# State-space stage: GpSimd forms six of the 32 input products in place of four

## The chip, the cores and the metric

The kernel runs on one core of one Trainium2 chip. The metric is the device time of one execution in microseconds (us); it is the time that the core needs from the first to the last instruction and what lies around it. Engines are named TensorE (PE), VectorE (DVE), ScalarE (ACT), GpSimd (POOL) and SyncE (SP), which issues most DMAs. A difference of less than about 0.2% can't be told from no change here.

## The reference, cut to what matters

The model is a chain of several stages (state-space layers, convolution with attention, graph attention, a mixture of experts, and so on). The change touches the first, a stack of 12 state-space layers over 8 images of 1024 positions and 64 channels, each scanned forward and backward with 16 states:

```python
def _ssm(x, dbc_w, dtp_w, dtp_b, A_log, Dp):
    A = -jnp.exp(A_log)
    dbc = jnp.einsum('bld,ed->ble', x, dbc_w)
    delta, Bm, Cm = jnp.split(dbc, [DT_RANK, DT_RANK + D_STATE], axis=-1)
    delta = jax.nn.softplus(jnp.einsum('blr,dr->bld', delta, dtp_w) + dtp_b)
    dA = jnp.exp(delta[..., None] * A)
    dBu = delta[..., None] * Bm[:, :, None, :] * x[..., None]
    def step(h, inputs):
        dA_t, dBu_t, C_t = inputs
        h = dA_t * h + dBu_t
        y = jnp.einsum('bdn,bn->bd', h, C_t)
        return (h, y)
    ...
    return y + x * Dp
def _block(x, p):
    ...
    xf = softplus(xp @ cfw.T + cfb); x1 = _ssm(xf, ...)
    xb = softplus(xp[:, ::-1, :] @ cbw.T + cbb); x2 = _ssm(xb, ...)[:, ::-1, :]
    return x1 * z + x2 * z + skip
```

For each state n the decay `dA`, the input `dBu` and the output factor `C` are arrays of [channels, positions]; the recurrence over positions is independent for each state and channel.

## The kernel before, in words

**Tiling.** Two images stand side by side on the 128 partitions (2 x 64 channels), so a tile is 128x1024. There are 4 pairs of images and 12 layers, so `ssm_stage` runs 48 turns. A turn has 32 steps: k = 0 to 15 are the 16 states of the forward scan, 16 to 31 those of the backward scan. What the next turn needs before its step 0 (normalisation, projections, `u`, `delta`, `dx`) is prepared during steps 9 to 31 of the running turn.

**One step.** For step k these works are done, each on its own engine, each written in the order of its engine by hand:

- ScalarE writes the decay `dA[k % 4]` as exp(delta * A) (line 455, in `decay`), three steps ahead of the scan.
- TensorE copies the B row of state n to all partitions: two matmuls of `sel` with `Bpart` into the PSUM tile `B_ps[k % 2]` (line 302, in `copies`).
- VectorE multiplies `B_ps` by `dx` in place (line 616, `input_part`), and then scans: h = decay * h + input along the 1024 positions, into `hst[k % 4]` (line 630, `scan`).
- SyncE fetches the C row, copied to all partitions from DRAM by two DMAs, into `Cb[k % 4]` (line 167, `fetch`), as soon as the output product four steps before is done.
- GpSimd multiplies h by that row into `hC[k % 4]` (line 535, `output_part`, the output product). It needs scan k, and the scan k + 4 needs it, since four tiles of h go round.
- TensorE adds `hC` to the sum `y_ps` by two matmuls with a unit matrix (line 308, `add_y`), three steps behind: at its position k it writes the B copy of step k + 1 first, then adds the product of step k - 3, and then does what `prepare_backward` and `prepare_next` put at k. TensorE takes these in order: a B copy stands behind all that an earlier position waits for.

**The steps aside.** In the steps of `ASIDE` the work is split otherwise. SyncE fetches the B row as it does the C rows, into the tile `drive` (line 174, `fetch_aside`, issued at its position k - 6, right after the fetch at k - 7); GpSimd multiplies that tile by `dx` in place (line 541, `input_aside`, after the output product of step k - 4); ScalarE writes the decay into the free PSUM tile `B_ps[k % 2]` (line 460, at its position k - 1, ahead of what it prepares there). VectorE then only scans, from `B_ps` and `drive`, and TensorE writes no copy. Before the change these are steps 5, 13, 21 and 29.

**What GpSimd does besides.** In the order of its stream: after the output product of step 3 the update of x by the turn before (line 579), at 4 `delta[1]`, at 6 `dx[1]`, at 12 the normalisation `xc<-xc,sq` (line 562), at 20 `u[0]` and at 22 `u[1]` (line 527), at 24 `delta[0]`, at 26 `dx[0]`. Within one position the output product comes first, then `input_aside`, then this preparing work. So there are 32 + 4 + 8 = 44 operations on 128x1024 tiles in a turn.

**Who waits for u[0].** TensorE's position 21 adds the output product of step 18 and then forms `w_dt * u[0]` (line 207); position 22 begins with the B copy of step 23:

```python
elif k == 21:
    after_act("cb_relu", t)
    after_pool("u0", t)
    product(w_dt[:, :], u[0])
```

After step 2 of the next turn VectorE forms the gate (line 636, `gz<-z,y_ps`), once in a turn; it marks the turns in the trace.

Of the kernel before, what the change touches and what calls it, by code (L numbers as in the profile page):

```python
# [2 lines left out]
P = 128  # L3
B, C, H, W = 8, 64, 32, 32
L = H * W
# [46 lines left out]
def ssm_stage(nc, x_in, params, consts, selectors, c_rows, x_sb):  # L52
# [11 lines left out]
    ALU, ACT = mybir.AluOpType, mybir.ActivationFunctionType  # L64
    TURNS = LAYERS * PAIRS
    STEPS = 2 * NST
    ASIDE = (5, 13, 21, 29)
    DEEP = 4
    PE_SHIFT, SHIFT, LATE = 3, 4, 3

# [9 lines left out]
    def aside(turn, k):  # L80

        return turn * len(ASIDE) + sum(m < k for m in ASIDE)

    pool_s = Steps("xhat u0 u1 delta0 dx0 delta1 dx1")

    with ExitStack() as ctx:
        def sb(name, shape, dt=fp32):
            return ctx.enter_context(nc.sbuf_tensor(name, shape, dt))

        def sem(name):  # L90
            return ctx.enter_context(nc.semaphore(name))
# [16 lines left out]
        Bpart = [sb(f"Bpart_{d}", [96, L], bf16) for d in range(2)]  # L108
        digit = sb("digit", [96, L], bf16)
        BCrow = some("BCrow", [4 * NST, L])  # L110
        drive = sb("drive", [P, L])
        dA, hst, hC, Cb = (some(n, [P, L], DEEP) for n in ("dA", "h", "hC", "Cb"))

        pp = ctx.enter_context(nc.psum_tensor("pp", [P, L], fp32))
# [7 lines left out]
        c_stored = [sem(f"c_stored{i}") for i in range(2)]  # L122
        c_here = [sem(f"c_here{i}") for i in range(DEEP)]
        gated, updated, sel_set = sem("gated"), sem("updated"), sem("sel_set")
        aside_here, aside_decay, aside_dbu = sem("aside_here"), sem("aside_decay"), sem("aside_dbu")

        halves = [slice(0, HALF), slice(HALF, L)]

# [9 lines left out]
        def dir_of(k):  # L138

            return (k % STEPS) // NST, k % NST  # L140

        def at(it, j):

# [2 lines left out]
        with nc.Block() as block:  # L146
            @block.sync
            def _(sp):
                sp.dma_start(x_sb[:, :, :], x_in).then_inc(loaded, 16)
                sp.dma_start(con[:, :], consts).then_inc(loaded, 16)  # L150
                for half in range(2):
                    sp.dma_start(soft[half][0:96, :], selectors[:, half * L:(half + 1) * L]).then_inc(loaded, 16)
                sp.dma_start(par[:, :], params[0, :, :]).then_inc(par_loaded, 16)

                def store_rows(d, t):

                    sp.wait_ge(act_done, act_s.after(f"C_copy{d}", t))
                    sp.dma_start(c_rows[d, :, :], BCrow[d][:, :]).then_inc(c_stored[d], 16)

                def fetch(k, t):  # L160

                    d, n = dir_of(k)
                    if n == 0:
                        sp.wait_ge(c_stored[d], t * 16 + 16)
                    for i in range(2):
                        row = c_rows[d, (2 + i) * NST + n:(2 + i) * NST + n + 1, :].broadcast_to([C, L])
                        sp.dma_start(Cb[k % DEEP][i * C:(i + 1) * C, :], row).then_inc(c_here[k % DEEP], 16)

                def fetch_aside(k):

                    d, n = dir_of(k)
                    for i in range(2):
                        row = c_rows[d, i * NST + n:i * NST + n + 1, :].broadcast_to([C, L])
                        sp.dma_start(drive[i * C:(i + 1) * C, :], row).then_inc(aside_here, 16)

                def turn(t, last_turn):

                    for k in range(STEPS):
                        if k == 9:
                            store_rows(1, t)  # L180
                            if not last_turn:
                                sp.wait_ge(pe_done, pe_s.after("D1", t) - 1)
                                sp.dma_start(par[:, :], params[bass.ds((t + 1) // PAIRS, 1), :, :].rearrange("o p w -> (o p) w")
                                             ).then_inc(par_loaded, 16)
                        if k == 27 and not last_turn:
                            store_rows(0, t + 1)
                        if (k + 6) % STEPS in ASIDE and not (last_turn and k + 6 >= STEPS):
                            sp.wait_ge(scanned, t * STEPS + k - 1)
                            fetch_aside((k + 6) % STEPS)
                        if k + DEEP >= STEPS and last_turn:  # L190
                            continue
                        sp.wait_ge(prod_ready, t * STEPS + k + 1)
                        fetch((k + DEEP) % STEPS, t + (k + DEEP) // STEPS)

                store_rows(0, 0)
                for k in range(DEEP):
                    fetch(k, 0)
                fetch_aside(ASIDE[0])
                with sp.Fori(0, TURNS - 1) as it:
                    turn(it, False)  # L200
                turn(TURNS - 1, True)
# [307 lines left out]
            def _(pool):  # L509
                G = nc.gpsimd  # L510
# [26 lines left out]
                def input_aside(t, k):  # L537

                    own(f"dx{dir_of(k)[0]}", t)
                    pool.wait_ge(aside_here, aside(t, k) * 32 + 32)  # L540
                    G.tensor_tensor(drive[:, :], dx[dir_of(k)[0]][:, :], drive[:, :], ALU.mult).then_inc(aside_dbu, 1)  # L541

                def prepare_backward(t, k):
                    if k == 4:
# [64 lines left out]
            @block.vector  # L609
            def _(dve):  # L610
                V = nc.vector

                def input_part(t, k):

                    dve.wait_ge(b_ready, inside((t, k)) + 1)
                    V.tensor_tensor(B_ps[k % 2][:, :], dx[dir_of(k)[0]][:, :], B_ps[k % 2][:, :], ALU.mult).then_inc(dbu_ready, 1)  # L616

                def scan(t, k, s, first=False):
                    step = (1, -1)[dir_of(k)[0]]
                    decayed, driven = dA[k % DEEP], B_ps[k % 2]  # L620
                    if k in ASIDE:
                        decayed, driven = B_ps[k % 2], drive
                        dve.wait_ge(aside_dbu, aside(t, k) + 1)
                        dve.wait_ge(aside_decay, aside(t, k) + 1)
                    else:
                        dve.wait_ge(dbu_ready, inside((t, k)) + 1)
                        dve.wait_ge(decay_ready, inside((t, k)) + 1)
                    if not first:
                        dve.wait_ge(prod_ready, s - DEEP + 1)
                    V.tensor_tensor_scan(hst[k % DEEP][:, ::step], decayed[:, ::step], driven[:, ::step],  # L630
                                         0.0, ALU.mult, ALU.add).then_inc(scanned, 1)

                def gate(t):
                    dve.wait_ge(y_added, (t + 1) * STEPS)
                    dve.wait_ge(updated, t + 1)
                    V.tensor_tensor(gz[:, :], z[:, :], y_ps[:, :], ALU.mult).then_inc(gated, 1)  # L636

                def position(it, j, last_turn):

                    t, k = at(it, j)  # L640
                    s = it * STEPS + j
                    scan(t, k, s, first=j < SHIFT)
                    if not (last_turn and k == STEPS - 1) and k + 1 not in ASIDE:
                        if k == NST - 1:
                            dve.wait_ge(pool_done, pool_s.after("dx1", t))
                        elif k == STEPS - 1:
                            dve.wait_ge(pool_done, pool_s.after("dx0", t + 1))
                        input_part(*((t, k + 1) if k + 1 < STEPS else (t + 1, 0)))

                dve.wait_ge(loaded, 64)  # L650
                V.memset(start[:, 3:4], 0.0).then_inc(gated, 1)
                dve.wait_ge(pool_done, pool_s.after("dx0", 0))
                input_part(0, 0)
                for j in range(SHIFT):
                    position(0, j, False)
                with dve.Fori(0, TURNS - 1) as it:
                    for j in range(SHIFT, SHIFT + STEPS):
                        position(it, j, False)
                        if j == STEPS + LATE - 1:
                            gate(it)  # L660
                for j in range(SHIFT, STEPS):
                    position(TURNS - 1, j, True)
                gate(TURNS - 1)
# [1758 lines left out]
def graph_stage(nc, att_rows, feat, tables, experts, tnT_sb, y_all, x, found):  # L2422
# [17 lines left out]
    with ExitStack() as outer:  # L2440
# [451 lines left out]
        with ExitStack() as ctx:  # L2892
# [12 lines left out]
            back = sb("back", [P, ROW_O])  # L2905
            ps = ctx.enter_context(nc.psum_tensor("k_ps", [P, HALF], fp32))
            ps2 = ctx.enter_context(nc.psum_tensor("k_ps2", [P, HALF], fp32))
            loaded, link, pe_done, exp_done, out_done = sem("loaded"), sem("link"), sem("pe"), sem("exp"), sem("out")

            with nc.Block() as block:  # L2910
                WIDE, EXPS, SHIFTED, LAST = 4, 12, 19, 22

                @block.sync
                def _(sp):
                    sp.dma_start(con[:, :], x["consts"]).then_inc(loaded, 16)
                    sp.dma_start(whole_run[:, :], x["first"][:, ECOLS - 2:ECOLS]).then_inc(loaded, 16)
                    sp.wait_ge(link, LAST)
                    sp.dma_start(carry_tbl, back[:, :]).then_inc(out_done, 16)
                    sp.wait_ge(out_done, 16)

                @block.tensor
                def _(pe):
# [463 lines left out]
```

## Time and profile before

| | us |
|---|---|
| median of 3 runs | 10232.95 |
| lowest and highest run | 10220.48, 10233.31 |
| the profiled execution | 10221.47 |
| its span, first to last instruction | 10219.7 |

| engine | busy us, share of the span |
|---|---|
| PE | 8073.3 (79%) |
| DVE | 7633.6 (75%) |
| POOL | 6829.2 (67%) |
| ACT | 5138.6 (50%) |

The page also cuts the span into 40 slices of 255 us. The state-space stage is the stretch from slice 3 to slice 23: there DVE and POOL are both at nine tenths of the slice or more, PE at eight, ACT at six, and PE's granted clock is at nine tenths or more of full speed. The first two slices sort edges and load; everything after slice 24 belongs to other stages.

### The profile page before, as it was taken

The numbers are of one execution on the slowest core, as the hardware profiler recorded it, in microseconds if no ns is written. First come the engines' busy times: TensorE is split into PE (matmuls) and PEld (weight loads), VectorE is DVE, ScalarE is ACT, GpSimd is POOL, SyncE is SP. The second block draws the span as 40 slices with busy tenths as digits, with TensorE's granted clock in tenths as the row PEclk, the third lists the DMA queues.
The fourth block names the chain that finished last, engine by engine and source line by source line (L and its number), as shares of the span: only waits on it lengthen the run. The fifth ranks groups of instructions, "written<-read, shape, count | busy, mean of one in ns | idle before, by whom it ended". The sixth has DMA issues, their size and how long they took to land. (4 is left out here: it accounts for less than half of the span.)

```text
span 10219.7 us, 112146 instructions
## 1 busy us (share of the span) xinstructions
PE 8073.3 (79%) x34375; PEld 3937.8 (39%) x34375; DVE 7633.6 (75%) x6810; ACT 5138.6 (50%) x6133; POOL 6829.2 (67%) x3866
## 2 busy tenths in 40 slices
PE   0158888888888888888888879799749999985769
PEld 0123333333333333333333333233237777753522
DVE  8769999999999999999999953477735655534144
ACT  0046666666666666666666623367615554421123
POOL 0059999999999999999999963300067777761047
PEclk9679999999999999999999988699969999965579
DMA  0057677677767766666676740000032222210022
GB/s 10 0 138 182 175 179 180 178 178 177 180 175 178 181 177 177 180 177 177 177 181 175 178 87 1 11 1 1 1 35 29 27 29 27 27 17 5 0 71 89
DMA packets 385896, 1064.96 MB, mean 104 GB/s; under 512 B 106434, under 2 KB 129602, under 8 KB 383378
## 3 DMA queue, kind: packets, MB, share of 16 engines
q1 hardware_dynamic: 338482, 1044.16, 39.8%
q0 software_dynamic: 47136, 17.04, 3.8%
q8 instruction: 181, 2.97, 0.1%
q14 instruction: 97, 0.79, 0.0%
HBM read 995.98 MB, written 63.50 MB: 104 GB/s over the span
## 5 line engine op out<-in xcount | busy, mean ns | idle before, releaser
L535 POOL TENSOR_TENSOR hC<-h,Cb 128x1024 f32<-128x1024 f32 x1536 | 3600.9, 2357 | 434.6 <-DVE h L630 413.7
L630 DVE TENSOR_TENSOR_SCAN h<-dA,B_ps 128x1024 f32<-128x1024 f32 x1344 | 3073.1, 2287 | 156.4
L308 PE MATMUL y_ps<-hC,con 128*128 128x512 f32 x6144 | 2969.9, 606 | 80.5 <-DVE gz L636 80.3
L455 ACT ACTIVATE dA<-delta,negA 128x1024 f32<-128x1024 f32 x1344 | 1535.3, 1145 | 1204.6 <-DVE h L630 1200.3
L616 DVE TENSOR_TENSOR B_ps<-dx,B_ps 128x1024 f32<-128x1024 f32 x1344 | 1623.9, 1208 | 166.3 <-PE B_ps L302 166.3
L308 PEld LDWEIGHTS y_ps<-hC,con 128*128 128x128 f32 x6144 | 1186.2, 194 | 1145.5 <-issue 943.2
L2626 POOL DMA_INDIRECT g_got<-scratch_node,g_idx x1152 | 1143.6, 993 | 359.8 <-issue 350.7
L302 PE MATMUL B_ps<-Bpart,sel 96*128 96x512 bf16 x2688 | 828.6, 390 | 648.0 <-DVE h L630 645.7
L2676 PE MATMUL g_pick<-g_third,g_hot 128*128 128x256 bf16 x10752 | 1260.9, 274 | 0.0
L2676 PEld LDWEIGHTS g_pick<-g_third,g_hot 128*128 128x128 bf16 x10752 | 1020.2, 98 | 203.8 <-issue 81.9
L2722 ACT ACTIVATE g_hot<-g_fill 128x512 bf16<-128x512 f32 x896 | 485.8, 594 | 653.2 <-PE g_fill L2659 651.5
L302 PEld LDWEIGHTS B_ps<-Bpart,sel 96*128 96x128 bf16 x2688 | 209.7, 99 | 1527.0 <-DVE h L630 1235.0
L2787 DVE COPY_PREDICATED g_pick<-g_bits,g_pick 128x512 f32<-128x512 int32 (+3 forms) x896 | 369.1, 412 | 539.6 <-PE g_pick L2676 515.3
L1387 ACT ACTIVATE g_both<-g_ab 128x1024 f32<-128x1024 f32 x512 | 497.1, 1023 | 212.6 <-PE g_ab L1309 212.0
L2478 POOL MEMSET r_ad<- 128x4 f32 x1 | 0.1, 102 | 885.6 <-POOLq L1512 885.6
L1309 PE MATMUL g_ab<-g_query,g_key 32*128 32x512 f32 x2048 | 494.4, 633 | 10.7 <-ACT g_both L1387 9.7
L1445 DVE TENSOR_REDUCE g_mrow<-g_top 128x1 f32<-128x1024 f32 x256 | 313.4, 1224 | 233.0 <-PE g_top L1337 223.9
L541 POOL TENSOR_TENSOR drive<-dx,drive 128x1024 f32<-128x1024 f32 x192 | 452.9, 2359 | 0.6 <-DMA drive<-scratch_c_rows 0.6
L630 DVE TENSOR_TENSOR_SCAN h<-B_ps,drive 128x1024 f32<-128x1024 f32 x192 | 434.9, 2265 | 0.0
L368 ACT ACTIVATE soft<-pp,par 128x1024 f32<-128x1024 f32 x192 | 212.8, 1108 | 413.1 <-PE pp L207 413.1
L2172 PE MATMUL o_ps<-o_con,o_key 128*128 128x128 f32 x224 | 50.5, 419 | 451.1 <-DVE o_key L2225 369.8
L592 POOL MEMSET start<- 128x1 f32 x1 | 0.1, 98 | 576.8 <-DMA soft<-in_selectors 576.8
(493 smaller groups left out, 11652.4 us busy)
## 6 DMA issues: line engine op xcount, KB each, us to landing
Cb<-scratch_c_rows SPq DMA_DIRECT2D x3072, 256.0 KB, 4.1
drive<-scratch_c_rows SPq DMA_DIRECT2D x384, 256.0 KB, 5.2
eb_share<-scratch_gate_rows SPq DMA_DIRECT2D x128, 256.0 KB, 3.5
scratch_c_rows<-BCrow SPq DMA_DIRECT2D x96, 256.0 KB, 4.0
scratch_edge<-g_out SPq DMA_DIRECT2D x64, 384.0 KB, 2.3
par<-in_ssm SPq DMA_DIRECT2D x48, 395.5 KB, 5.3
g_got<-scratch_node,g_idx POOLq DMA_INDIRECT x1152
scratch_place<-s_zero SPq DMA_DIRECT2D x4, 1024.0 KB, 11.1
```

Source lines behind the costliest of these rows:

```text
L302: last = nc.tensor.matmul(B_ps[k % 2][:, hs], sel[:, n, :], Bpart[d][:, hs], start=True, stop=True)
L308: last = nc.tensor.matmul(y_ps[:, hs], con[:, K_ID:K_ID + P], hC[k % DEEP][:, hs], start=(k == 0), stop=(k == STEPS - 1))
L455: A(dA[k % DEEP][:, :], delta[d][:, :], ACT.Exp, scale=negA[:, n:n + 1]).then_inc(decay_ready, 1)
L535: G.tensor_tensor(hC[k % DEEP][:, :], hst[k % DEEP][:, :], Cb[k % DEEP][:, :], ALU.mult).then_inc(prod_ready, 1)
L541: G.tensor_tensor(drive[:, :], dx[dir_of(k)[0]][:, :], drive[:, :], ALU.mult).then_inc(aside_dbu, 1)
L616: V.tensor_tensor(B_ps[k % 2][:, :], dx[dir_of(k)[0]][:, :], B_ps[k % 2][:, :], ALU.mult).then_inc(dbu_ready, 1)
L630: V.tensor_tensor_scan(hst[k % DEEP][:, ::step], decayed[:, ::step], driven[:, ::step], 0.0, ALU.mult, ALU.add).then_inc(scanned, 1)
L1309: last = M(pair_ps[h][:, halves[branch]], key[p % 3][rows, j * P:(j + 1) * P], query[p % 3][rows, halves[half]], start=True, stop=True)
L1387: A(both[g % 2][:, h, :, :].rearrange("p a t -> p (a t)"), pair_ps[h][:, :], ACT.Exp).then_inc(exped, 1)
L2626: nc.gpsimd.indirect_dma_start(out=got[g][:, j, :], out_offset=None, in_=node_tbl, in_offset=Off(ap=idx[b % 2][:, at + j:at + j + 1], axis ...
L2676: last = nc.tensor.matmul(to, ones[:, q, v, k, :], third[part][:, v * RESTS:(v + 1) * RESTS, :].rearrange("p r f -> p (r f)"), start=(v == ...
L2722: A(hot[unit_no(c, u) % 2][:, q, half * 2:half * 2 + 2, :, :].rearrange("p v k e -> p (v k e)"), full("match", (c, u), half, q)[:, :], ACT ...
```

## The change

It does three things. `ASIDE` becomes 4, 9, 14, 19, 24, 29: six steps of a turn go by GpSimd, five apart, and 4 follows 29 after seven. The tile `drive` becomes two tiles that are used in turn, each with its own semaphore for the fetched rows; the place of the step within `ASIDE` picks the tile. And in another stage (`graph_stage`, once in an execution) one DMA signals `loaded` in place of a semaphore of its own, so that the count of semaphores stays.

```diff
-    ASIDE = (5, 13, 21, 29)
+    ASIDE = (4, 9, 14, 19, 24, 29)
...
-        drive = sb("drive", [P, L])
+        drive = some("drive", [P, L])
...
+        def drive_of(k):
+            return drive[ASIDE.index(k) % 2]
...
-                        sp.dma_start(drive[i * C:(i + 1) * C, :], row).then_inc(aside_here, 16)
+                        sp.dma_start(drive_of(k)[i * C:(i + 1) * C, :], row).then_inc(aside_here[ASIDE.index(k) % 2], 16)
...
-                    pool.wait_ge(aside_here, aside(t, k) * 32 + 32)
-                    G.tensor_tensor(drive[:, :], dx[dir_of(k)[0]][:, :], drive[:, :], ALU.mult).then_inc(aside_dbu, 1)
+                    pool.wait_ge(aside_here[ASIDE.index(k) % 2], (t * (len(ASIDE) // 2) + ASIDE.index(k) // 2) * 32 + 32)
+                    G.tensor_tensor(drive_of(k)[:, :], dx[dir_of(k)[0]][:, :], drive_of(k)[:, :], ALU.mult).then_inc(aside_dbu, 1)
...
                     if k in ASIDE:
-                        decayed, driven = B_ps[k % 2], drive
+                        decayed, driven = B_ps[k % 2], drive_of(k)
...
-                    sp.dma_start(carry_tbl, back[:, :]).then_inc(out_done, 16)
-                    sp.wait_ge(out_done, 16)
+                    sp.dma_start(carry_tbl, back[:, :]).then_inc(loaded, 16)
+                    sp.wait_ge(loaded, 48)
```

The first place is GpSimd's stream, steps 17 to 20 of the kernel before. `hC` is an output product, `drive` the input product of a step aside, `u_0` what TensorE's position 21 waits for; the REGISTER_ALU and ISA rows are waits.

```order
L541 TENSOR_TENSOR drive<-dx_1,drive 128x1024
L531 REGISTER_ALU
L532 ISA
L535 TENSOR_TENSOR hC_2<-h_2,Cb_2 128x1024
L531 REGISTER_ALU
L532 ISA
L535 TENSOR_TENSOR hC_3<-h_3,Cb_3 128x1024
L531 REGISTER_ALU
L532 ISA
L535 TENSOR_TENSOR hC_0<-h_0,Cb_0 128x1024
L513 REGISTER_ALU
L527 TENSOR_TENSOR u_0<-relu_0,soft_0 128x1024
```

The same engine after the change, steps 19 and 20 (the lines stand four higher).

```order
L539 TENSOR_TENSOR hC_3<-h_3,Cb_3 128x1024
L535 REGISTER_ALU
L536 ISA
L539 TENSOR_TENSOR hC_0<-h_0,Cb_0 128x1024
L544 ISA
L545 TENSOR_TENSOR drive_0<-dx_1,drive_0 128x1024
L517 REGISTER_ALU
L531 TENSOR_TENSOR u_0<-relu_0,soft_0 128x1024
```

Before, the product of step 21 stands three output products ahead of `u_0`; now that of step 24 stands right ahead of it, in the same position.

The second place is SyncE's queue after the change, from the B row of step 19 (`drive_1`, at the head of position 13) to that of step 24 (`drive_0`, at the head of position 18); `Cb` are C rows, fetched one position after the other.

```order
L177 DMA drive_1<-scratch_c_rows 64x1024 x2
L195 REGISTER_ALU
L170 DMA Cb_1<-scratch_c_rows 64x1024 x2
L195 REGISTER_ALU
L170 DMA Cb_2<-scratch_c_rows 64x1024 x2
L195 REGISTER_ALU
L170 DMA Cb_3<-scratch_c_rows 64x1024 x2
L195 REGISTER_ALU
L170 DMA Cb_0<-scratch_c_rows 64x1024 x2
L195 REGISTER_ALU
L170 DMA Cb_1<-scratch_c_rows 64x1024 x2
L177 DMA drive_0<-scratch_c_rows 64x1024 x2
```

Before, one such fetch stands in the queue every eight steps, into one tile; now one stands there every five, and they take turns between the tiles.

## Rows read from the trace of the kernel before

**Rows 1.** Gates in 46 full turns: op xcount: ns min/median/max, first and last start us.

```profile
L636 DVE TENSOR_TENSOR gz<-z,y_ps x47: 1210/1210/1212, 745.7 to 5861.7; 128x1024 f32<-128x1024 f32 x47
```

**Rows 2.** DVE's groups in those turns: xcount | busy us, mean ns | idle before us, releaser.

```profile
L616 DVE TENSOR_TENSOR B_ps<-dx,B_ps 128x1024 f32<-128x1024 f32 x1286 | 1553.8, 1208 | 117.4 <-PE B_ps L302 117.4
```

**Rows 3.** POOL's groups in those turns, output products and products of steps aside.

```profile
L535 POOL TENSOR_TENSOR hC<-h,Cb 128x1024 f32<-128x1024 f32 x1469 | 3443.9, 2358 | 400.5 <-DVE h L630 381.0 <-PE y_ps L308 9.3 <-issue 7.2
L541 POOL TENSOR_TENSOR drive<-dx,drive 128x1024 f32<-128x1024 f32 x184 | 434.1, 2359 | 0.0
```

**Rows 4.** Timeline of DVE around the gate, scans 3 to 6: start us, us, operation.

```profile
3080.46 1.21 DVE L616 TENSOR_TENSOR B_ps<-dx,B_ps 128x1024 f32<-128x1024 f32 x1
...
3082.70 2.28 DVE L630 TENSOR_TENSOR_SCAN h<-dA,B_ps 128x1024 f32<-128x1024 f32 x1
3084.90 1.21 DVE L616 TENSOR_TENSOR B_ps<-dx,B_ps 128x1024 f32<-128x1024 f32 x1
3086.23 2.29 DVE L630 TENSOR_TENSOR_SCAN h<-dA,B_ps 128x1024 f32<-128x1024 f32 x1
3088.44 2.27 DVE L630 TENSOR_TENSOR_SCAN h<-B_ps,drive 128x1024 f32<-128x1024 f32 x1
...
3091.95 2.29 DVE L630 TENSOR_TENSOR_SCAN h<-dA,B_ps 128x1024 f32<-128x1024 f32 x1
```

**Rows 5.** Timeline of POOL, step 20 of one turn.

```profile
2808.86 2.37 POOL L535 TENSOR_TENSOR hC<-h,Cb 128x1024 f32<-128x1024 f32 x1 [1.17 <-DVE h L630]
2811.18 2.36 POOL L527 TENSOR_TENSOR u<-relu,soft 128x1024 f32<-128x1024 f32 x1
```

**Rows 6.** Timeline of PE, position 21 in that turn and in another.

```profile
2813.60 1.98 PE L207 MATMUL pp<-u,w_dt 128*128 128x512 f32 x4 [2.62 <-POOL u L527]
...
1145.82 3.29 PE L207 MATMUL pp<-u,w_dt 128*128 128x512 f32 x4 [2.62 <-POOL u L527]
```

**Rows 7.** Timeline of DVE, scan 20 and step 23 of the first turn, 23 of the other.

```profile
2806.30 2.29 DVE L630 TENSOR_TENSOR_SCAN h<-dA,B_ps 128x1024 f32<-128x1024 f32 x1
...
2816.05 1.23 DVE L616 TENSOR_TENSOR B_ps<-dx,B_ps 128x1024 f32<-128x1024 f32 x1 [1.75 <-PE B_ps L302]
2817.40 2.29 DVE L630 TENSOR_TENSOR_SCAN h<-dA,B_ps 128x1024 f32<-128x1024 f32 x1
...
1149.97 1.23 DVE L616 TENSOR_TENSOR B_ps<-dx,B_ps 128x1024 f32<-128x1024 f32 x1 [3.44 <-PE B_ps L302]
1151.32 2.29 DVE L630 TENSOR_TENSOR_SCAN h<-dA,B_ps 128x1024 f32<-128x1024 f32 x1
```

**Rows 8.** Stretch of the second turn: busy us by engine, granted clock, DMA share, GB/s.

```profile
1145.80:1149.20 3.40, 3.38 (x5) 1.26 (x6) 0.73 (x1) 0.05 (x1) 3.40 (x2) 0.58 0.27 64
```

**Rows 9.** Timeline of POOL, eight operations without idle time from step 4 on.

```profile
3090.03 2.35 POOL L535 TENSOR_TENSOR hC<-h,Cb 128x1024 f32<-128x1024 f32 x1
...
3099.30 2.34 POOL L550 TENSOR_TENSOR dx<-delta,u 128x1024 f32<-128x1024 f32 x1
...
3108.53 2.37 POOL L541 TENSOR_TENSOR drive<-dx,drive 128x1024 f32<-128x1024 f32 x1
```

**Rows 10.** Timeline of POOL, the normalisation of step 12 and output products 13 to 15.

```profile
3006.66 2.35 POOL L562 TENSOR_TENSOR xc<-xc,sq 128x1024 f32<-128x1024 f32 x1
3008.98 7.00 POOL L535 TENSOR_TENSOR hC<-h,Cb 128x1024 f32<-128x1024 f32 x3
```

**Rows 11.** Timeline of SP, the fetches after output product 14.

```profile
3013.67 1.08 SPq L167 DMA_DIRECT2D Cb<-scratch_c_rows  x2
3014.80 1.24 SPq L174 DMA_DIRECT2D drive<-scratch_c_rows  x2
```

**Rows 12.** The tile drive: issue to landing, in all and for that pair.

```profile
DMA to landing us min/median/max: 4.5/5.2/8.0
...
DMA to landing us min/median/max: 4.9/5.2/5.4
```

**Rows 13.** Timeline of ACT, the operation that waits for the normalisation.

```profile
3009.05 1.24 ACT L428 ACTIVATE xc<-xc,par 128x1024 f32<-128x1024 f32 x1 [0.94 <-POOL xc L562]
```

More of the change, by code:

```diff
@@ L124, in ssm_stage @@
         gated, updated, sel_set = sem("gated"), sem("updated"), sem("sel_set")
-        aside_here, aside_decay, aside_dbu = sem("aside_here"), sem("aside_decay"), sem("aside_dbu")
+        aside_here, aside_decay, aside_dbu = [sem(f"aside_here{i}") for i in range(2)], sem("aside_decay"), sem("aside_dbu")
         halves = [slice(0, HALF), slice(HALF, L)]
@@ L197, in _ @@
                     fetch(k, 0)
-                fetch_aside(ASIDE[0])
+                for k in ASIDE[:1]:
+                    fetch_aside(k)
                 with sp.Fori(0, TURNS - 1) as it:
@@ L2907, in graph_stage @@
             ps2 = ctx.enter_context(nc.psum_tensor("k_ps2", [P, HALF], fp32))
-            loaded, link, pe_done, exp_done, out_done = sem("loaded"), sem("link"), sem("pe"), sem("exp"), sem("out")
+            loaded, link, pe_done, exp_done = sem("loaded"), sem("link"), sem("pe"), sem("exp")
             with nc.Block() as block:
```

## The prediction, made before the changed kernel ran

> **What bounds the kernel now.** I looked first at the page's slices, for the stage in which the change lies: VectorE and GpSimd are both near full there, so neither totals nor shares tell which of them sets the pace. The gates give the length of a turn: (5861.7 - 745.7) / 46 = 111.22 us [rows 1]. The groups of those turns give who waits for whom: VectorE is idle in one place alone, 117.4 us in 46 turns or 2.55 us in a turn, for TensorE's B copy [rows 2], while GpSimd waits 381.0 us, or 8.3 us in a turn, for VectorE's scans [rows 3]. So VectorE sets the pace, with one hole in each turn.
>
> The timeline gives VectorE's steps [rows 4]: scan to scan 3.53 us where an input product lies between, 2.21 into a step aside, 3.51 out of it, and the gate adds 3082.70 - 3080.46 - 1.33 = 0.91. A turn of before is 24 x 3.53 + 4 x (2.21 + 3.51) + 0.91 = 108.5, and the hole makes it 111.2.
>
> The hole is at step 23. Output product 20 waits for its scan, `u[0]` follows at 2811.18 [rows 5], TensorE's product of `u[0]` starts 2.42 later, after 2.62 idle [rows 6], the B copy of step 23 stands behind it, and scan 23 starts at 2817.40 [rows 7], 6.22 after the start of `u[0]`. In the other turn shown that product takes 3.29 in place of 1.98 at a granted clock of 0.58 (a mixture of the full 2.4 GHz and the half of it, 1.2) [rows 8], VectorE is idle for 3.44 in place of 1.75, and scan 23 comes 1151.32 - 1145.82 + 2.42 = 7.92 after `u[0]` [rows 7]. The mean hole, 2.55, is 0.80 over that of the first turn, so the mean distance from `u[0]` to scan 23 is 7.02.
>
> **What the change does to VectorE.** Two input products a turn go, each worth 2 x 3.53 - 2.21 - 3.51 = 1.34. VectorE alone would need 20 x 3.53 + 6 x 5.72 + 0.91 = 105.8 a turn, 2.7 less. TensorE also loses two pairs of copies, and ScalarE's decays only change their target tile. These cost nothing: both have idle time beside them, as GpSimd's and VectorE's waits above name neither ScalarE nor, outside the hole, TensorE for more than 9.3 us in all.
>
> **What it does to GpSimd.** Its operations follow one another every (3108.53 - 3090.03) / 8 = 2.31 us [rows 9]; I use 2.315, since a sum over many is wanted, and 0.145 for the small operation ahead of the update. With 46 operations in place of 44 it needs 46 x 2.315 + 0.15 = 106.6 a turn, already 0.8 over VectorE. More counts the order. Put scan 3 at 0. GpSimd has caught up with VectorE by then (below), so output product 3 starts at 2.55, the distance from a scan's start to its product's where the product waited (2808.86 - 2806.30, step 20 [rows 5, 7]). From it to `u[0]` the new order has 18 output products (3 to 20) and eight others: the update, `delta[1]`, `dx[1]`, the normalisation, and the products of steps 9, 14, 19 and 24. These are 26 x 2.315 + 0.145 = 60.3, and `u[0]` starts at 62.9 if GpSimd never waits. Does VectorE keep it fed? Scan k starts at, product k could start 2.55 later, and GpSimd reaches it at:
>
> - k = 4: scan 2.2, possible 4.8, reached 7.3
> - k = 8: 16.3, 18.9, 23.5
> - k = 12: 29.1, 31.6, 35.1
> - k = 16: 41.9, 44.4, 49.0
> - k = 20: 54.6, 57.2, 58.3
>
> It is GpSimd that is late at each. Before, at k = 20, it was reached at 2.55 + 23 x 2.315 + 0.15 = 55.9 and possible only at 59.9: the same stretch was VectorE's. That is the heart of the change: the stretch from step 3 to `u[0]` passes from VectorE to GpSimd, and the product of step 24, in front of `u[0]`, lies wholly on the path.
>
> **The rest of the turn.** From scan 23 to scan 3 of the next turn VectorE has two steps aside (24, 29): 8 x 3.53 + 2 x 5.72 + 0.91 = 40.6. GpSimd has 20 operations from `u[0]` to output product 2 of the next turn, ending 48.6 after `u[0]` started, while scan 3 comes 7 + 40.6 after it and its product 2.55 later, at 50.2 or more: caught up. So one turn is 40.6 + 2.55 + 60.3 + (waits in GpSimd's stretch) + (distance from `u[0]` to scan 23).
>
> **Waits in GpSimd's stretch.** A B row is asked for after output product k - 7. From the start of that product (3008.98 + 2.31 = 3011.29) it is 2.38 to the C row's DMAs, 1.13 more to the B row's, 0.64 to the second of them [rows 10, 11], and 5.4 to its landing [rows 12]: 9.55. For steps 14 and 24 only output products lie between, four operations or 9.26, so GpSimd waits 0.3. In this stretch SyncE issues every 2.3 us in place of 3.5, so I take 0.35 each, 0.7 in a turn. For steps 9, 19, 29 another operation lies between and covers it; what covers that of 4 is GpSimd's own wait for VectorE. The bounds are the row's ends, 4.5 (no wait) and 8.0 (2.9 each), the second far from that pair; for the range I take up to 1 each.
>
> The Trainium skill ("SBUF — State Buffer", section The DMA setup-cost knee) gives a transfer about 2 us plus its bytes at 436 GB/s, by which one of 256 KB would take an estimated 2.6 us. No fetch here landed in less than 4.5 [rows 12]; by the skill's figure the 0.7 would be nothing and the forecast below 33 us less.
>
> **From u[0] to scan 23.** Before, 7.02 in the mean, between 6.22 and 7.92. TensorE's idle time ahead of the product grows. Its last work there is adding output product 18, done about 4.3 after that product starts or, by the wait of the copy of step 22 for scan 20, at about 59.2; its product of `u[0]` starts at 62.9 + 0.7 + 2.4 = 66.0. That is 7 us of idle time in place of 2.62. After the short one the clock was already lowered in turns like the second shown, and a longer one can only make that likelier: I take 7.6, with 7.02 and 7.92 as bounds.
>
> The Trainium skill ("TensorE: Matmul & The Clock Gate", section HAM oscillation — how this bites in real kernels) says that where TensorE's work is short against its waits, each new piece of work starts at the lower clock. The second turn shown agrees (0.58), the first doesn't. By that rule alone the distance would be 7.9 and the forecast 14 us more.
>
> **TensorE and ScalarE elsewhere.** The nearest thing to a new wait: the normalisation comes 15 operations after product 3, at 37.8, ScalarE starts 2.39 later and takes 1.24 [rows 10, 13], TensorE's projection 1.7, and from the start of a copy to its scan 2.0 (6.22 - 2.42 - 1.8): scan 17 could start at 45.1 and would by VectorE at 45.4. If it is late by 0.5 nothing follows, since GpSimd is 1.1 or more behind up to step 20. I take 0. The decay of step 24 stands on ScalarE behind what waits for the product of `u[0]`, and by the same count ends just ahead of scan 24; 0 too.
>
> The DMA's semaphore in the other stage is used once: 0.
>
> **The sum.** 40.6 + 2.55 + 60.3 + 0.7 + 7.6 = 111.8 in place of 111.22: 0.6 more a turn, and 28 us over 47 turns with a hole. The last turn has no hole and is VectorE's: 2.7 less. In all +25 us: the profiled execution's 10221.5 would be 10246.5. It lies 11.5 below the median of the runs shown, so on their scale 10233 + 25 = 10258, slower by 0.25%.
>
> **The rivals.**
> - **A: the waits vanish.** The B rows land in time (4.5, the row's least) and the clock falls no oftener than before: 40.6 + 2.55 + 60.3 + 7.0 = 110.5, 0.7 less a turn, -36 us: 10197, faster. It decides where the B row lands in under 5.1 and the distance stays at 7.0. For it speaks that the DMAs' share leaves room; against it TensorE's longer idle time. 0.10.
> - **B: waits of 0.7, but the clock as before.** 40.6 + 2.55 + 60.3 + 0.7 + 7.0 = 111.2: 0 a turn, -3 us: 10230. Against it again the 7 us. 0.18.
> - **C: the change does what it says.** VectorE keeps the pace, with a hole as before: 105.8 + 2.55 = 108.4, -135 us: 10098. It needs GpSimd to reach product 20 early, against the count of 26 operations. 0.04.
> - **D: the fetches are late.** GpSimd's closer rhythm crowds the queue, each of the two waits is 1, and the clock is always low: 113.4 a turn, +100 us: 10333. 0.12.
> - **The forecast**, 0.56. Its own range: waits of 0.3 to 1.1 and distances of 7.3 to 7.9 make 111.1 to 112.4, 10225 to 10290.
>
> **How the numbers follow.** From a measured difference of 0.2% (20 us, about what can be told from no change) the forecast's case is slower in about two thirds of its 0.56: 0.38, with D 0.50. Same: its other third 0.18 and B 0.18, 0.36. Faster: A and C, 0.14. The range leaves out D, C and half of A: 10205 to 10295.
>
> **What would show it.** In the profile after: turns of 111.8 by the gates; GpSimd's idle time near 5 us a turn in place of 8.7, some of it now put down to the DMAs of `drive` at steps 14 and 24; VectorE's hole, still one place, near 111.8 - 105.8 = 6 us, in front of the input product of step 23; TensorE idle for about 7 us ahead of the product of `u[0]`, which takes over 3 us in most turns. The forecast is wrong if GpSimd waits for scans between steps 4 and 20, or if VectorE has holes elsewhere.

## The result, and the profile after

The changed kernel takes 10305.44 us (median of 4 runs, 10295.09 to 10327.67) against 10232.19 for the kernel before: a ratio of 1.0077, 95% interval 1.0059 to 1.0095. It is slower by 73 us. The forecast was slower by 25 with a range up to 10295: the side was right, the size a third of the measured, and the time lies outside the range.

The profiled execution took 10327.67 (span 10325.9), 106 us over that of before. The gates, in 46 full turns of the kernel after (op xcount: ns min/median/max, first and last start us), answer [rows 1]:

```profile
L640 DVE TENSOR_TENSOR gz<-z,y_ps x47: 1208/1209/1212, 747.3 to 5940.1; 128x1024 f32<-128x1024 f32 x47
```

A turn is now (5940.1 - 747.3) / 46 = 112.89 us in place of 111.22. That is 77 us over 46 turns. The other 29 us of this pair of profiles lie nearly all behind the last of these gates, mostly in other stages: from it to the end of the span it is 4358.0 before and 4385.8 here. The experiments below, whose other stages are those of one of these two kernels, have anything from 4353.6 to 4384.8 there, so I don't count those 29 for the change. Turns tell of the stage alone, medians of the whole kernel. The profiled execution of the kernel after is the highest of its four runs.

The groups of VectorE and GpSimd in those turns (count | busy us, mean ns | idle before us, releasers) answer [rows 2, 3]:

```profile
L620 DVE TENSOR_TENSOR B_ps<-dx,B_ps 128x1024 f32<-128x1024 f32 x1196 | 1446.3, 1209 | 306.1 <-PE B_ps L306 305.5
L634 DVE TENSOR_TENSOR_SCAN h<-B_ps,drive 128x1024 f32<-128x1024 f32 x276 | 626.0, 2268 | 4.2 <-ACT B_ps L464 3.0 <-POOL drive L545 0.2
...
L539 POOL TENSOR_TENSOR hC<-h,Cb 128x1024 f32<-128x1024 f32 x1473 | 3445.8, 2360 | 244.4 <-DVE h L634 228.8 <-PE y_ps L312 5.6 <-issue 4.5
L545 POOL TENSOR_TENSOR drive<-dx,drive 128x1024 f32<-128x1024 f32 x277 | 654.1, 2361 | 28.8 <-DMA drive<-scratch_c_rows 27.6
```

VectorE has 90 input products fewer, as it should, but is idle for 305.5 us where it was 117.4, all of it for TensorE's B copies. GpSimd waits less for scans (228.8 in place of 381.0), and 27.6 us for the new fetches. No operation became longer: VectorE's scans from `dA` take 2287 ns in the mean in both kernels and its input products 1208 and 1209, GpSimd's output products 2358 and 2360. So it isn't that the two engines slow each other down; the loss is in waits.

One turn shows the path. GpSimd at step 20, TensorE at position 21, VectorE at step 23 (start us, us, operation, idle time and its releaser) answer [rows 5 to 7]:

```profile
2841.85 2.35 POOL L545 TENSOR_TENSOR drive<-dx,drive 128x1024 f32<-128x1024 f32 x1 [0.47 <-DMA drive<-scratch_c_rows]
2844.16 2.34 POOL L531 TENSOR_TENSOR u<-relu,soft 128x1024 f32<-128x1024 f32 x1
```

```profile
2846.55 3.78 PE L211 MATMUL pp<-u,w_dt 128*128 128x512 f32 x4 [6.30 <-POOL u L531]
2850.13 0.97 PE L306 MATMUL B_ps<-Bpart,sel 96*128 96x512 bf16 x2
```

```profile
2851.14 1.23 DVE L620 TENSOR_TENSOR B_ps<-dx,B_ps 128x1024 f32<-128x1024 f32 x1 [6.51 <-PE B_ps L306]
2852.49 2.29 DVE L634 TENSOR_TENSOR_SCAN h<-dA,B_ps 128x1024 f32<-128x1024 f32 x1
2854.73 2.29 DVE L634 TENSOR_TENSOR_SCAN h<-B_ps,drive 128x1024 f32<-128x1024 f32 x1
```

The product of step 24 stands in front of `u[0]` and waits 0.47 for its row; TensorE is idle for 6.30 before its product, which takes 3.78, more than in the longer turn of before (3.29); VectorE waits 6.51. Over the 46 turns the idle time lies between 4.61 and 6.51, 5.68 in the mean (before: 2.62 in every turn), and the product takes 3.29 to 3.78, 3.70 in the mean (before: 1.98 to 3.56, 2.56 in the mean). The stretch of TensorE's product and copy in the same turn (busy us by engine, granted clock, DMA share, GB/s) answers [rows 8]:

```profile
2846.50:2851.10 4.60, 4.55 (x7) 1.98 (x8) 0.00 (x0) 0.73 (x1) 4.60 (x3) 0.52 0.23 74
```

The granted clock is 0.52: nearly the whole stretch lies at the lower level, 1.2 GHz.

### The profile page after: what moved, and what is told of

Its sections match the earlier page's. It is cut to its first block and busy times, and to the rows that moved or that the text cites. A ratio compares the mean times of both kernels' runs of the same rounds, so it can differ in the third digit from the quotient of the medians.

```text
span 10325.9 us, 111956 instructions
## 1 busy us (share of the span) xinstructions
PE 8143.6 (79%) x34183; PEld 3980.3 (39%) x34183; DVE 7527.4 (73%) x6714; ACT 5140.3 (50%) x6133; POOL 7049.8 (68%) x3962
## 5 line engine op out<-in xcount | busy, mean ns | idle before, releaser
L312 PE MATMUL y_ps<-hC,con 128*128 128x512 f32 x6144 | 3000.0, 614 | 170.0 <-DVE gz L640 149.9
L634 DVE TENSOR_TENSOR_SCAN h<-dA,B_ps 128x1024 f32<-128x1024 f32 x1248 | 2853.7, 2287 | 144.3
L459 ACT ACTIVATE dA<-delta,negA 128x1024 f32<-128x1024 f32 x1248 | 1430.3, 1146 | 1368.0 <-DVE h L634 1362.2
L620 DVE TENSOR_TENSOR B_ps<-dx,B_ps 128x1024 f32<-128x1024 f32 x1248 | 1509.2, 1209 | 361.2 <-PE B_ps L306 360.6
L306 PE MATMUL B_ps<-Bpart,sel 96*128 96x512 bf16 x2496 | 785.0, 397 | 358.5 <-DVE h L634 350.5
L545 POOL TENSOR_TENSOR drive<-dx,drive 128x1024 f32<-128x1024 f32 x288 | 680.0, 2361 | 37.8 <-DMA drive<-scratch_c_rows 36.5
L634 DVE TENSOR_TENSOR_SCAN h<-B_ps,drive 128x1024 f32<-128x1024 f32 x288 | 653.2, 2268 | 4.4 <-ACT B_ps L464 3.0
L211 PE MATMUL pp<-u,w_dt 128*128 128x512 f32 x384 | 269.5, 841 | 269.0 <-POOL u L531 266.8
```

The source lines that it names most:

```text
L306: last = nc.tensor.matmul(B_ps[k % 2][:, hs], sel[:, n, :], Bpart[d][:, hs], start=True, stop=True)
L312: last = nc.tensor.matmul(y_ps[:, hs], con[:, K_ID:K_ID + P], hC[k % DEEP][:, hs], start=(k == 0), stop=(k == STEPS - 1))
L459: A(dA[k % DEEP][:, :], delta[d][:, :], ACT.Exp, scale=negA[:, n:n + 1]).then_inc(decay_ready, 1)
L545: G.tensor_tensor(drive_of(k)[:, :], dx[dir_of(k)[0]][:, :], drive_of(k)[:, :], ALU.mult).then_inc(aside_dbu, 1)
```

## The experiments

Every ratio is against runs of the kernel before on the same chip. "Turn" is from the gates. Means, smallest and largest values of a distance are of the 46 full turns of the trace. Differences in us between two changed kernels compare medians measured beside different runs of the kernel before (whose medians are 10232.19 to 10242.96), so they are good to some 10 to 20 us; for smaller ones the turns are the better evidence.

### The tiles alone

```diff
-    ASIDE = (4, 9, 14, 19, 24, 29)
+    ASIDE = (5, 13, 21, 29)
```

> The changed kernel with the steps of before (5, 13, 21, 29): only the two tiles, their semaphores and the other stage's semaphore are left of the change. Order theory (the loss comes from the product of step 24 standing ahead of u[0] and from GpSimd's stretch of 26 operations) and load theory (the loss comes from two more products and fetches in a turn, wherever they stand): both 10232 within 15 us, turn 111.2. If the tiles or semaphores themselves cost something: 10250 or more.

10230.32 against 10233.43, ratio 0.9997 (0.9987 to 1.0007), turn (5864.2 - 745.6) / 46 = 111.27. The two tiles, their semaphores and the other stage's semaphore cost nothing that can be measured. So the loss comes from which steps are aside.

### No more work, but a product in front of u[0]

```diff
-    ASIDE = (4, 9, 14, 19, 24, 29)
+    ASIDE = (5, 13, 24, 29)
```

> The changed kernel with four steps aside, 5, 13, 24, 29: no more work than before on any engine, but the product of step 24 in front of u[0]. Order theory: u[0] starts 2.3 us later against scan 20, and scan 23 is 15.1 us after scan 20 in place of 11.9, less 1.3 since step 21 is no longer aside in that stretch but 24 is behind it: turn 113.1, about 10320. Load theory: as before, 10232 within 15 us.

10352.66, ratio 1.0108 (1.0091 to 1.0125). Its gates, as above:

```profile
L640 DVE TENSOR_TENSOR gz<-z,y_ps x47: 1210/1210/1211, 746.4 to 5978.9; 128x1024 f32<-128x1024 f32 x47
```

That is 113.75 a turn, with four steps aside, as before, and slower than with six. The load theory falls: one product moved by three steps costs 2.5 us a turn. The order theory had 113.1 and reckoned with the longest distance of before, 7.9, from `u[0]` to scan 23; it is 8.14 in the mean here, and the two steps behind scan 23 are 0.36 longer than it had them (2.36 and 3.71 in place of 2.20 and 3.51).

### u[0] first

```diff
-                    if k + 4 in ASIDE:
+                    if k + 4 in ASIDE and k != 20:
                         input_aside(t, k + 4)
                     prepare_backward(t, k)
                     if not last_turn:
                         prepare_next(t + 1, k)
+                    if k == 20 and k + 4 in ASIDE:
+                        input_aside(t, k + 4)
```

> The changed kernel with u[0] formed ahead of the product of step 24 in GpSimd's position 20; all else and all work as changed. Order theory: 25 operations in place of 26 up to u[0], and no wait for the B row of 24 among them, 2.3 to 2.7 us less a turn: 10305 - 115 = 10190. Load theory: no change, 10305. Clock theory (the loss lies in the lower granted clock after the long idle time of TensorE): idle time is still above 4 us, so 10290 to 10305.

10149.00, ratio 0.9911 (0.9895 to 0.9928): 156 us less than the changed kernel, and faster than the kernel before, with all the work of the changed one. Its gates and VectorE's waits for the B copies in those turns (us in total, times, longest us):

```profile
L642 DVE TENSOR_TENSOR gz<-z,y_ps x47: 1207/1210/1211, 743.2 to 5778.9; 128x1024 f32<-128x1024 f32 x47
```

```profile
DVE B_ps L622 <- PE B_ps L306: 144.2, 83, 4.2
```

The turn is 109.47, 3.4 less. The expectation had 2.3 to 2.7, for the one operation and its wait, and 2.63 is what the stretch from product 3 to `u[0]` lost (58.64 in place of 61.27). The rest is the distance from `u[0]` to scan 23, 7.26 in place of 8.16: TensorE's idle time ahead of its product, expected above 4, is 3.01 in the mean, and the product takes 2.89 in place of 3.70. So the two causes are not independent: the position of the product lengthens the idle time, and a longer idle time goes with a lower clock. The next runs test whether it is the cause.

### TensorE's idle time filled

```diff
                         after_act("cb_relu", t)
+                        for hs in halves * 4:
+                            nc.tensor.matmul(pp[:, hs], con[:, K_ID:K_ID + P], xp[:, hs], start=True, stop=True)
                         after_pool("u0", t)
```

> The changed kernel with eight matmuls of 128x512 more on TensorE at its position 21, ahead of the wait for u[0] (they write the tile that the product of u[0] then overwrites, and take about 7 us). Clock theory: product and copy run at full clock, scan 23 comes 6.2 us after the start of u[0] in place of 8.2, 1.9 us less a turn: 10215. Order theory has this as its last term and expects the same; it expects GpSimd's stretch unchanged at 61.3. Load theory: 10305. If the added matmuls end behind u[0], less is gained.

10306.51, ratio 1.0067 (1.0051 to 1.0084): no gain. TensorE's timeline tells why:

```profile
2843.21 7.03 PE L284 MATMUL pp<-xp,con 128*128 128x512 f32 x16
2850.08 1.88 PE L211 MATMUL pp<-u,w_dt 128*128 128x512 f32 x4
```

The product takes 1.88 in place of 3.78, so the clock is full; but it starts about 1.8 late, because the added matmuls last longer than the idle time (7.03 against 5.68), and scan 23 still comes 7.95 after the start of `u[0]`. What the clock gave, the queue took. This run alone can't tell the theories apart, so I made the added work shorter (`halves * 3`):

> As the run with the added matmuls, with six in place of eight: in that run they took 7.03 us and ended 1.8 us after u[0] was done, so the wait was only replaced by them. Six take 5.2 us. Clock theory: scan 23 at 6.3 after the start of u[0] in place of 8.16, turn 111.1, 10305 - 85 = 10220. If the clock is not what makes this distance long: 10300.

10240.76, ratio 1.0011 (1.0002 to 1.0021), turn (5876.9 - 752.8) / 46 = 111.39. Scan 23 comes 6.29 after the start of `u[0]` in the mean, and between 6.19 and 6.48, as the clock theory says. The expected time was 10220, and the turn is 0.3 over the expected 111.1: product 3 to `u[0]` takes 61.46 and scan 23 to scan 3 takes 41.00, together 0.37 more than in the changed kernel (VectorE's holes at step 5, told of below, are 67 us here and 33 there). So some 65 us of the changed kernel's time are the low clock at this place, and the idle time is what brings it: with it filled, the product is at full clock in every turn. Part of that the kernel before pays too; the same there, with `halves * 1`:

> The kernel before with two matmuls of 128x512 more (1.7 us) at TensorE's position 21, in its idle time of 2.62. Clock theory: every turn is like the shorter ones, scan 23 at 6.2 after u[0] in place of 7.03 in the mean, 0.8 less a turn: 10232 - 38 = 10194. Otherwise 10232.

10202.42, ratio 0.9970 (0.9957 to 0.9982), turn (5828.5 - 745.5) / 46 = 110.50; the distance is 6.21 to 6.25 in every turn. TensorE's row of one turn, with 0.92 of idle time left:

```profile
2800.07 1.98 PE L207 MATMUL pp<-u,w_dt 128*128 128x512 f32 x4 [0.92 <-POOL u L529]
```

Work whose result is thrown away makes the kernel before faster by 0.3%, 31 us. The change's own share of the low clock is the difference of the two, 65 - 31 = 34 of its 73 us. Each of these has an interval of 10 us or more to either side, so "about half" is what can be said; the turns agree (1.50 less in one, 0.72 in the other, 36 us over 46 turns).

### The fetches one position earlier

```diff
-                        if (k + 6) % STEPS in ASIDE and not (last_turn and k + 6 >= STEPS):
+                        if (k + 6) % STEPS in ASIDE and k + 6 not in (14, 24) and not (last_turn and k + 6 >= STEPS):
                             sp.wait_ge(scanned, t * STEPS + k - 1)
                             fetch_aside((k + 6) % STEPS)
+                        if k + 7 in (14, 24):
+                            sp.wait_ge(scanned, t * STEPS + k - 1)
+                            fetch_aside(k + 7)
```

> The changed kernel with the B rows of steps 14 and 24 fetched one position earlier. GpSimd's waits for them, 0.8 us a turn with what else it waits for in that stretch, go to 0.1: 10305 - 30 = 10275. If the fetch then comes out of the same queue no earlier, or the C rows behind it become late: 10305 or more.

10286.39, ratio 1.0057 (1.0040 to 1.0075), 19 us less than the changed kernel, within the noise of the two. GpSimd's waits (us in total, times, longest us):

```profile
POOL hC L542 <- DVE h L637: 242.8, 177, 2.4
POOL hC L542 <- PE y_ps L315: 15.3, 9, 1.7
POOL hC L542 <- issue: 3.0, 17, 0.2
POOL drive L548 <- DMA drive<-scratch_c_rows: 0.2, 1, 0.2
```

The waits for the rows are gone, 27.6 to 0.2, but those for scans and for TensorE grow by 24. Of that 20 stand at steps 18 and 20 (9.6 us there in the changed kernel, 29.8 here), all of it in the 18 turns in which VectorE had waited at step 5 (below). The turn is (5931.3 - 750.3) / 46 = 112.63, 0.26 less.

### The copy of step 23 out of the queue

```diff
-                    elif k == 21:
+                    elif k == 22:
                         after_act("cb_relu", t)
                         after_pool("u0", t)
                         product(w_dt[:, :], u[0])
```

> The changed kernel with TensorE's product of u[0] at position 22 in place of 21, so that the copy of step 23 no longer stands behind it. If the copy alone makes the hole: it closes, GpSimd sets the pace, turn 107, about 10030. Queue theory with the next in line: ScalarE's decay of step 24 stands behind the same product (2.4 + 3.5 for the product, 2.1 for two activations, two decays, 10.4 after the start of u[0], about where scan 24 starts now, 10.5), so scan 23 comes early and scan 24 does not: 10290 to 10305.

10258.76, ratio 1.0021 (1.0011 to 1.0031). VectorE's waits (us in total, times, longest us):

```profile
DVE h L634 <- ACT B_ps L464: 177.7, 46, 6.2
DVE B_ps L620 <- PE B_ps L306: 67.2, 43, 2.9
```

The hole has moved by one step: scan 24 waits for ScalarE's decay, which stands behind the same product, 46 times, once in each turn. That is what the queue theory said, though it gains 47 us where I expected 15 at most: in the mean scan 24 comes 9.0 after `u[0]` in place of 10.5, since TensorE has done its copy and sum before it waits and idles less (1.97 in the mean, 3.26 at most), and its product takes 2.19 in place of 3.70. The same edit in the kernel before, where 24 is not aside:

> The kernel before with TensorE's product of u[0] at position 22 in place of 21. Queue theory: there is no step aside at 24 whose decay could be next in line, the copy of step 23 is free, VectorE has no hole left: turn 108.6, 10232 - 2.6 x 47 = 10110. If the next in line (the copy of step 24, behind that product now) binds: 10150 to 10230.

10115.12, ratio 0.9882 (0.9866 to 0.9899), turn (5740.7 - 741.8) / 46 = 108.67, all that is left of VectorE's waits in those turns:

```profile
DVE B_ps L616 <- PE B_ps L302: 4.6, 4, 1.2
```

One line moved closes, in the kernel before, the hole that the change had widened. The turn is VectorE's own work, reckoned as 108.5 in the prediction.

### Put together

> The changed kernel with u[0] ahead of the product of step 24, the B rows of 14 and 24 fetched one position earlier and four matmuls of 128x512 in TensorE's idle time. If the terms add: 41.0 + 2.6 + 58.1 + 6.3 = 108.0 a turn, 1.5 less than with u[0] first alone (10149): 10080. If VectorE's lateness takes the place of the waits: 10110.

10149.63, ratio 0.9912 (0.9896 to 0.9929), no better than `u[0]` first alone. Its turn is 109.20 where 108.0 was the sum of the terms. The terms don't add. With `u[0]` earlier the added matmuls (four) are again too long: `u[0]` starts at 2886.48 in the turn below, TensorE could take it 2.42 later, at 2888.90, and takes it at 2889.86.

```profile
2886.43 3.60 PE L287 MATMUL pp<-xp,con 128*128 128x512 f32 x8
2889.86 1.88 PE L214 MATMUL pp<-u,w_dt 128*128 128x512 f32 x4
```

And GpSimd waits 25.8 us for rows of `drive` after all, now that of step 4, whose cover (GpSimd's wait for VectorE) is gone.

> The changed kernel with u[0] ahead of the product of step 24, the earlier fetches, and the product of u[0] at TensorE's position 22. The hole is then at scan 24, behind ScalarE's decay, 9.0 after the start of u[0] as in the run with that product later: 58.1 + 2.6 + 9.0 + (41.0 - 2.3) = 108.4 a turn, 10100.

10136.83, ratio 0.9900 (0.9883 to 0.9916), against an expected 10100. The turn is 109.00 in place of 108.4. TensorE is now hardly ever idle ahead of the product of `u[0]` (0.02 in the mean) and takes it late, so scan 24 comes 9.36 after `u[0]` and not 9.0. ScalarE's decay and the scan that waits for it, in one turn:

```profile
2776.30 1.12 ACT L467 ACTIVATE B_ps<-delta,negA 128x1024 f32<-128x1024 f32 x1
```

```profile
2777.61 2.29 DVE L639 TENSOR_TENSOR_SCAN h<-B_ps,drive 128x1024 f32<-128x1024 f32 x1 [1.42 <-POOL hC L542]
```

The profile puts this wait down to GpSimd, but the output product that the scan needs, that of step 20, was done long before; the decay ends at 2777.42, just ahead of the scan. The stretch from product 3 to `u[0]` is 58.57 in place of 58.1, since GpSimd waits 21 us for scan 20 in the 46 turns.

Last, six steps aside with 26 in place of 24, so that none stands right ahead of `u[0]`, the later product of `u[0]`, and the row of 14 fetched one position earlier:

```diff
-    ASIDE = (4, 9, 14, 19, 24, 29)
+    ASIDE = (4, 9, 14, 19, 26, 29)
...
-                    elif k == 21:
+                    elif k == 22:
```

> Six steps aside, 4, 9, 14, 19, 26, 29 (26 in place of 24), the B row of 14 fetched one position earlier, and the product of u[0] at TensorE's position 22. Nothing aside stands ahead of u[0] or close behind it; the decay of step 26 comes 14 after u[0] by ScalarE's stream and scan 26 about 13.4. Queue theory: GpSimd's 46 operations, 106.6, are the bound, turn 107 to 108, 10035 to 10085. Load theory (six are too many wherever they stand): above 10232.

10095.58, ratio 0.9856 (0.9840 to 0.9873), the fastest of all. Turn (5715.6 - 743.1) / 46 = 108.10, and GpSimd's waits in those turns:

```profile
POOL hC L542 <- DVE h L637: 32.6, 50, 1.1
POOL drive L548 <- DMA drive<-scratch_c_rows: 24.2, 42, 2.1
POOL hC L542 <- issue: 1.2, 6, 0.2
```

58 us in 46 turns, 1.3 a turn: here GpSimd is the bound, and 106.6 of its own work and 1.3 of waits make 107.9 of the 108.1. The expectation ended at 10085. Over four steps aside with TensorE's line moved in the same way (10115) six gain 20 us, which is at the edge of what can be told from no change (ratios 0.9840 to 0.9873 and 0.9866 to 0.9899); the turns, 108.10 and 108.67, say the same, 26 us over 46. It is no more, since GpSimd fills up as VectorE empties.

## Why the prediction was right on the side and wrong on the size

The stage took 112.89 a turn where 111.8 was forecast, between the 112.4 that the forecast's own range ended with and the 113.4 of rival D. The means of 46 turns, term by term, as the prediction put them:

| term | forecast | measured | off |
|---|---|---|---|
| scan 23 to scan 3 | 40.6 | 40.82 | +0.22 |
| scan 3 to its product | 2.55 | 2.64 | +0.09 |
| GpSimd's 26 operations and waits | 60.3 + 0.7 | 61.27 | +0.27 |
| `u[0]` to scan 23 | 7.6 | 8.16 | +0.56 |

**From `u[0]` to scan 23: the term that failed.** It was mis-sized, and its bound most of all. I took the longest distance of before, 7.92, as the upper end. That was a case after 2.62 of idle time; after the idle time of the changed kernel, 4.61 to 6.51, the product runs at the lower clock from its start in most turns, and in the one shown the copy behind it too (3.78 and 0.97, at 0.52). In no turn of before does the product take more than 3.56. The measured turns lie between 7.60 and 8.42. A bound read from turns with the shorter wait was no bound for the longer one. It is 26 us of the 52 missing in the stage, and the range built on it was too narrow. The idle time itself was forecast as 7 and is 5.68 in the mean, so its size was not what made the term too small; that the clock falls because of it, the filled runs show (a distance of 6.29 with it filled, 8.16 without). Here the Trainium skill ("TensorE: Matmul & The Clock Gate", section HAM oscillation — how this bites in real kernels) says that where TensorE's work is short against its waits each new piece of it starts at the lower clock, and it was nearer than my value. The trace of the kernel after agrees for most turns: by the granted clock, the product of `u[0]` started at the lower level in 37 of the 46 turns, and in the other nine the clock fell during it. In the kernel before it started at full clock in all 46 turns and fell during the product in 27, so my words that the second turn shown agrees with the rule were too strong. The 7.9 that I had put on it came from a row of before and was too small as well.

**GpSimd's stretch: right in its work, 0.13 short in its waits.** 18 products and eight others, without waits, are 61.27 - 0.83 = 60.4 in the trace, against 60.3. That GpSimd sets the pace from step 3 to `u[0]` holds: it is idle there for 0.83 of 61.27, and with `u[0]` one operation earlier the stretch is 2.63 shorter. (The run with the product moved shows less: there GpSimd still waits for VectorE on the way to step 20, 6.1 us a turn where it is 3.8 before; what it shows is that a product right ahead of `u[0]` lies on the path whoever sets the pace.) The waits are 0.83 in place of 0.7: 27.6 us in 46 turns for the rows, 0.6 a turn, as forecast, and most of the rest, 9.6 us, for scans at steps 18 and 20. The prediction named waits for scans between steps 4 and 20 as a sign that it is wrong, and its table showed a distance of only 1.1 at step 20. They come from a place that it had excluded: VectorE's hole at step 5. There the copy of step 5 stands behind the sum that waits for the gate, and the sum runs at the lower clock in some turns. Before and after, one turn each:

```profile
3082.92 1.98 PE L308 MATMUL y_ps<-hC,con 128*128 128x512 f32 x4 [1.71 <-DVE gz L636]
```

```profile
748.66 3.47 PE L312 MATMUL y_ps<-hC,con 128*128 128x512 f32 x4 [3.19 <-DVE gz L640]
```

In 18 turns of the kernel after the sum or the product behind it is slow, the copy of step 5 comes late, and VectorE waits 32.8 us there in all. Those 18 have all but 0.1 of the 9.6 us that GpSimd then waits at 18 and 20. The longer idle time (3.19 in every turn in place of 1.71) doesn't explain the slow sums: before they were slow in more turns, 28. What the change did is to take step 5 out of the steps aside, so that a copy now stands behind them.

The rows of `drive` landed in 4.5 to 7.2 us after the change, 5.2 in the median, as before. "No fetch here landed in less than 4.5" holds for `drive` alone: C rows landed from 3.3 on, in both kernels. And the 436 GB/s that the prediction took from the Trainium skill ("SBUF — State Buffer", section The DMA setup-cost knee) stands there for all 16 ports and goes with transfers to 128 partitions, while each of these goes to 64; the 2.6 us were not worked out for such a transfer. They don't enter the sum.

**Scan 23 to scan 3.** The decay of step 24 was costed at 0, "just ahead of scan 24". ScalarE's stream in the turn shown has it at 2853.42 to 2854.54, and scan 24 starts at 2854.73, where 2854.69 would be free: just ahead in that turn, late by up to 0.37 in others. Scans 23 to 24 and 24 to 25 are 2.34 and 3.58 in the mean in place of 2.20 and 3.51, which is 0.21 of the 0.22. The cover I named was real and had no margin; in the run with the later product it became the hole.

**The rest.** The gain on VectorE was read right (90 input products fewer in the 46 turns), and went into the hole: 306 us idle in place of 117, of which 265 at step 23, 5.8 a turn where 6 was forecast. The holes elsewhere, which the prediction had named as a sign that it is wrong, are 33 of the 79 waits and 40 us. The 0.09 at step 3 I can't explain; it is 4 us, and the runs with four steps aside (5 in place of 4) don't have it. GpSimd's 20 operations from `u[0]` on end 46.3 after it and not 48.6, a slip of one operation that changes nothing, since it waits for scan 3 either way. And rivals A, B and C fell. D (+100) came nearest in size, and half of it was right: the clock low in every turn. Its other half, 2 us a turn of late fetches, was 0.6.

## What to carry to other kernels

When work is moved to an engine with idle time, look first at what stands behind the new operation in that engine's own stream, and who waits for that: the same six products cost 73 us in one order and save 84 in another, and 147 with step 26 in place of 24, one fetch earlier and one line of TensorE's stream moved. And when a wait grows, what follows it may not only come later but also run slower, so a bound must be read from waits as long as the new one. Moving the waiting instruction one place back in TensorE's stream, and nothing else, was worth 1.2% in the kernel before, more than the six products in their better order (0.9%).

## What the runs showed of the hardware that I had not expected

TensorE's clock fell in 27 of 46 turns with idle time of 2.62 us ahead of the product of `u[0]` (kernel before), and in every turn with 4.91 (the run with the product moved) or with 4.61 to 6.51 (kernel after); with 0.92 it fell in none. The length of one idle stretch is not all, though: the sum behind the gate was slow in 28 turns after 1.71 us of idle time (kernel before), in 18 after 3.19 (kernel after), and in 38 after the same 3.19 where the idle time ahead of `u[0]` was filled with six matmuls. The same product took 1.98 at full clock, 3.29 with the clock low for most of it, and 3.78 with it low throughout. Two matmuls whose result is thrown away (1.7 us) in idle time of 2.62 brought every turn to the fast case and gained 31 us; six (5.2 us) in the idle time of the kernel after gained 65, eight (7.03) gained nothing since they ran past its end.
